# Eight normalisation scalings moved to ScalarE, two subtractions to GpSimd, and one store moved behind two others

### What is the reference?

```python
def _layernorm(x, axis=-1, eps=1e-05):
    m = jnp.mean(x, axis=axis, keepdims=True)
    v = jnp.var(x, axis=axis, keepdims=True)
    return (x - m) / jnp.sqrt(v + eps)

# attn: x is 4 x 1024 x 128 (float32), 16 heads of 8, 256 relative positions, causal softmax over
#   (q k^T + bias gathered from q rel_key^T) * scale, then out @ Wo + bo
# ffn: silu(x w1^T s1) * (x w2^T s2) -> gelu(h1) -> gelu(h2) -> w3, ternary weights, hidden 512
x = x + _layernorm(_L0_attn_ref(_layernorm(x), Wq, bq, Wk, bk, Wv, bv, Wo, bo, rel_key))
x = x + _layernorm(_L0_ffn_ref(_layernorm(x), ...))
return x
```

### What was edited?

ScalarE takes the eight `(x - mean) * rstd` operations of each batch, 128 x 128 each, behind its copies of q and k out of PSUM. GpSimd takes both remainders of the bound: the first ahead of a batch's three re-ordering copies, the second between the second copy and the third. SyncE issues the store of the bound's parts behind the stores of the high and mid parts instead of ahead of them.

```diff
 # sync, in batch(b)
-                if not first:
-                    shift(b - 1)
                 for part, made in enumerate((s_hi, s_mid, s_low)):
+                    if not first and part == 2:
+                        shift(b - 1)
 # gpsimd
+            def shift_rest(b):
+                pool.wait_ge(s_mhi, b * 2 + 1)
+                nc.gpsimd.tensor_tensor(m_rest[:, :], m_neg[:, :], m_parts[:, 0, :], ALU.subtract).then_inc(s_mr, 1)
+            def shift_low(b):
+                pool.wait_ge(s_mhi, b * 2 + 2)
+                nc.gpsimd.tensor_tensor(m_parts[:, 2, :], m_rest[:, :], m_parts[:, 1, :], ALU.subtract).then_inc(s_mr, 1)
             for b in range(B):
+                if b > 0:
+                    shift_rest(b - 1)
                 for part, (made, n) in enumerate(((s_hi, b * 2 + 1), (s_mid, b * 2 + 1), (s_low, b * 2 + 1))):
+                    if b > 0 and part == 2:
+                        shift_low(b - 1)
                     pool.wait_ge(made, n)
...
+            shift_rest(B - 1)
+            shift_low(B - 1)
 # vector: shift_rest and shift_low of every batch leave it, and in layernorm(b)
                 dve.wait_ge(s_std, b + 1)
+                if not first:
+                    dve.wait_ge(s_xh, b)
                 nc.vector.reciprocal(rstd[:, :], std[:, :]).then_inc(s_ln, 1)
...
-                dve.wait_ge(s_ln, b * LNS + 5)
-                if not first:
-                    dve.wait_ge(s_tr, b * 2)
-                for t in range(NB):
-                    last = nc.vector.tensor_scalar(xh[:, t, :], tile(t), rstd[:, t:t + 1], nmr[:, t:t + 1],
-                                                   ALU.mult, ALU.add)
-                last.then_inc(s_xh, 1)
 # scalar
+            def normalise(b, first):
...
+                act.wait_ge(s_ln, b * LNS + 5)
+                if not first:
+                    act.wait_ge(s_tr, b * 2)
+                for t in range(NB):
+                    last = nc.scalar.activation(xh[:, t, :], tile(t), ACT.Identity, scale=rstd[:, t:t + 1],
+                                                bias=nmr[:, t:t + 1])
+                last.then_inc(s_xh, 1)
 # scalar, in batch(b), behind the copy of k
                 if not last_batch:
+                    normalise(b + 1, False)
                     transposed(b + 1, False)
 # scalar, ahead of the loop
             root(0)
+            normalise(0, True)
             transposed(0, True)
```

More of the change, by code:

```diff
@@ L409, in gap @@
                                         axis=AX.X).then_inc(s_gap, 1)
[L411 to L417, removed]
             def batch(b, first, last_batch):
@@ L423, in batch @@
                     gap(b - 1)
-                if not first:
-                    shift_rest(b - 1)
                 dve.wait_ge(s_kf, b + 1)
@@ L456, in batch @@
                                         bv_b[:, :, :].rearrange("p n (g x) -> p g n x", g=BG), ALU.add).then_inc(s_vst, 1)
-                if not first:
-                    shift_low(b - 1)
                 dve.wait_ge(s_mid, b * 2 + 1)
@@ L484, in _ @@
             gap(B - 1)
-            shift_rest(B - 1)
             dve.wait_ge(s_gap, B)
@@ L491, in _ @@
             nc.vector.tensor_scalar(gap_any[:, :], gap_one[:, :], LIMIT, None, ALU.is_gt).then_inc(s_gap, 1)
-            shift_low(B - 1)
             dve.wait_ge(s_gsum, 1)
@@ L500, in root @@
                 nc.scalar.activation(std[:, :], var_e[:, :], ACT.Sqrt).then_inc(s_std, 1)
+            def normalise(b, first):
+                tile = lambda t: x_all[:, b * S + t * E:b * S + (t + 1) * E] if isinstance(b, int) \
+                    else x_all[:, bass.ds(b * S + t * E, E)]
+                act.wait_ge(s_ln, b * LNS + 5)
[5 more added lines that the diff above has]
+                last.then_inc(s_xh, 1)
             def transposed(b, first):
```

### What did one profiled run look like?

How to read it: one execution, slowest core, us unless ns; L and a number is a source line. 1 busy time by engine, 2 the same in 40 slices (tenths; PEclk the granted TensorE clock), 3 DMA queues, 4 the chain that set the end, 5 groups by cost and what they waited for, 6 DMA issues and landing times. The chain is left out here.

```text
span 803.7 us, 19151 instructions
## 1 busy us (share of the span) xinstructions
PE 652.4 (81%) x8080; PEld 476.3 (59%) x8080; DVE 560.3 (70%) x942; ACT 554.5 (69%) x663; POOL 291.1 (36%) x187
## 2 busy tenths in 40 slices
PE   0686636499999999999999999985379899898892
PEld 0333215367676676766857667665258678686681
DVE  7599954477778788787887778754634757768544
ACT  0255543398798988989888898883536867778572
POOL 8053335408054080631706227000170181351902
PEclk9878865599999999999999999997689999999997
DMA  3333384114224142131422314005200000000001
GB/s 62 82 117 123 122 224 93 30 31 100 65 55 118 32 102 82 52 102 32 121 63 63 91 32 123 2 3 177 72 2 2 0 1 1 1 26 2 1 27 53
DMA packets 38914, 49.91 MB, mean 62 GB/s; under 512 B 7330, under 2 KB 30450, under 8 KB 36402
## 3 DMA queue, kind: packets, MB, share of 16 engines
q1 hardware_dynamic: 38826, 48.66, 22.6%
HBM read 36.71 MB, written 11.94 MB: 61 GB/s over the span
## 5 line engine op out<-in xcount | busy, mean ns | idle before, releaser
L812 PE MATMUL p_s<-q_sb,k_sb 96*128 96x128 bf16 (+1 forms) x1600 | 171.0, 249 | 17.4 <-DVE probs L922 14.9
L996 ACT ACTIVATE probs<-p_s 128x1024 f32<-128x1024 f32 x160 | 156.2, 1017 | 16.6 <-DVE p_s L931 10.2
L996 ACT ACTIVATE probs<-probs 128x1024 f32<-128x1024 f32 x128 | 133.5, 1055 | 42.5 <-DVE probs L922 42.3
L856 PE MATMUL p_o<-probs,v_sb 128*32 128x128 f32 (+1 forms) x3200 | 157.2, 327 | 6.2 <-ACT probs L996 3.8
L812 PEld LDWEIGHTS p_s<-q_sb,k_sb 96*128 96x128 bf16 x1600 | 112.5, 100 | 76.2 <-issue 28.9
L775 POOL TENSOR_SCALAR_AFFINE_SELECT even_b<-even_b 128x2048 f32<-128x2048 f32 x32 | 75.4, 2357 | 219.5 <-ACT even_b L1007 219.5
L922 DVE TENSOR_TENSOR probs<-p_s,even_b 128x1024 f32<-128x1024 f32 x96 | 114.9, 1218 | 27.1 <-PE p_s L812 14.7
L856 PEld LDWEIGHTS p_o<-probs,v_sb 128*32 128x32 f32 x3200 | 83.7, 110 | 38.5 <-issue 8.1
L1425 PE MATMUL p_z<-hid_hi,h_hi 128*128 128x512 f32 x256 | 101.8, 398 | 1.8 <-POOL hid_lo L1341 1.8
L1428 PE MATMUL p_z<-hid_lo,h_hi 128*128 128x512 f32 x256 | 100.7, 393 | 0.0
L833 PE MATMUL p_s<-q_rows,rel_w 72*128 72x64 bf16 x2048 | 84.7, 197 | 18.5 <-DVE probs L922 8.7
(11 more groups left out here) (155 smaller groups left out, 941.8 us busy)
## 6 DMA issues: line engine op xcount, KB each, us to landing
k_sb<-k_dram SPq DMA_DIRECT2D x48, 192.0 KB
q_sb<-q_dram SPq DMA_DIRECT2D x16, 576.0 KB
q_rows<-qr_dram SPq DMA_DIRECT2D x42, 192.0 KB
x_all<-in_L_attn_x_dram SPq DMA_DIRECT2D x8, 512.0 KB, 4.2
q_dram<-q_parts SPq DMA_DIRECT2D x12, 256.0 KB, 3.2
k_dram<-k_parts SPq DMA_DIRECT2D x12, 256.0 KB, 3.4
qr_dram<-q_turned SPq DMA_DIRECT2D x12, 256.0 KB, 3.4
h_nat<-in_L_ffn_h_w_dram SPq DMA_DIRECT2D x2, 1024.0 KB, 9.6
```

The source lines that it names most:

```text
L812: last = nc.tensor.matmul(slot[:, c:c + n * BLK], k_sb[hg][:, h * S + j * BLK:h * S + (j + 1) * BLK], ap(q_sb[hg], at, [[HG * S, KROWS], [ ...
L856: last = nc.tensor.matmul(p_o[32 * h:32 * h + 32, at:at + blocks * BLK], v_sb[hg][:, j, h * 32:(h + 1) * 32], probs[n % PBUFS][:, h, col * ...
L996: nc.scalar.activation(to, got, ACT.Exp, scale=SCALE).then_inc(t_exp, 1)
```

### How fast was the old version?

| | |
|---|---|
| time, median of 3 runs | 805.19 us (803.17 to 805.85) |
| profiled execution, its own time | 805.46 us |
| span of the profiled execution | 803.7 us |
| busy in the span: PE, DVE, ACT, POOL | 81%, 70%, 69%, 36% |
| stage one, from the start to the issue of its last store | 121.88 us |
| first matmul of stage two | 126.46 us |
| busy from 55 to 76 us (21 us, the third pass of the batches): PE, DVE, ACT, POOL | 14.77, 20.34, 11.87, 6.83 us |
| granted TensorE clock in that stretch, share of full speed | 0.84 |
| from 95 to 123 us: DVE, ACT, POOL busy; mean busy share of the DMA engines | 17.83, 9.60, 7.98 us; 0.78 |

### Did it help?

The kernel now needs 0.88% more time.

The changed kernel takes 811.42 us (median of 7 runs, 808.87 to 814.47), the kernel before 804.39 us in runs of the same time: a ratio of 1.0088, 95% interval 1.006 to 1.0115, or 7.0 us more. The profiled execution of it took 812.51 us, its span 810.8 us, 7.1 us more than the 803.7 us of before. The loss arises in stage one: its last store is issued 8.2 us later, and the first matmul of stage two starts at 134.70 us where it started at 126.46; 1.1 us of the 8.2 is made good behind it. (A ratio in this document goes over all runs of both kernels; it can differ by up to 0.2% from the quotient of their medians.)

The account below looks back on a forecast made before the run. The prediction took stage one as a serial head whose end moves the kernel's end. It summed +2.6 us in the tail and -2 to +2 in front of it to +1.8, so 807.0 us, range 802.5 to 811.5.

Parts of the forecast that it names:

- Stage one is a serial head: Stage one to stage two: stage two starts only when the bound's last store has landed, so stage one's end moves the kernel's.
- Little of the 4.5 us that VectorE loses per pass is kept: Middle passes: eight scalings and two subtractions leave VectorE, about 4.5 us a pass, but little of it shortens the pass.
- the passes give 0 to 2 us together: Middle passes of stage one: all of them together were expected to gain 0 to 2 us.
- The eight scalings on ScalarE: Middle passes, behind ScalarE's copy of k: estimated at 1.3 to 1.9 us for all eight.
- about 1 us in the first pass and as before in the others: Transposes in the middle passes: about 1 us later in the first pass, roughly as before in the others.
- Most of ScalarE's 4.30 us wait for the k store goes: Last batch of stage one: earlier stores take away most of the 4.30 us that ScalarE waits for the k store.
- the loads start 1 to 3 us sooner: End of stage one: the earlier stores let the loads for stage two start 1 to 3 us sooner.
- The bound's third store: Last batch: the bound's store queues behind loads and six stores; ScalarE already waits 6.37 us, and its landing may hardly move.
- Two subtractions on GpSimd make the tail 2.6 us longer: Behind the landing of the bound's store: high part, remainder, mid part, remainder, 4.66 us before, become 2.6 us longer.
- The 2.51 in the forecast: GpSimd: time taken for a subtraction of 1024 elements a partition, 2.51 us, twice VectorE's.
- The sum: Whole kernel: +2.6 in the tail and -2 to +2 in front of it, given as +1.8 us, so 807.0 us.
- The way to a faster kernel: VectorE as limit: two middle passes 2 us shorter each, last batch 3 more, near 801 us; chance of faster 0.22.

### Why the time went up, and by more than was forecast

The main cause is the two subtractions moved to GpSimd. With the rest of the change left in and only these put back on VectorE, the kernel took 1.0024 times the time before (1.0008 to 1.0039) instead of 1.0088 (1.006 to 1.0115); with these alone moved it took 1.0049 (1.0034 to 1.0064). Over all eight combinations of the three parts, the subtractions cost 0.57% (4.6 us at 805 us), the scalings on ScalarE 0.33% (2.6 us), the place of the store of the bound's parts nothing that could be seen; each of these is good to about 0.16%, an estimate from the runs' intervals. So the subtractions are the larger part and the scalings a second one that is also clear of zero.

Point by point:

- *Stage one is a serial head, so its end moves the kernel's end.* This held: the first matmul of stage two comes 4.6 us behind the issue of the last store before and after; it came 8.2 us later, and the span grew by 7.1 us.
- *Little of the 4.5 us that VectorE loses per pass is kept, and the passes give 0 to 2 us together.* The first half held, and the second is the step that failed. The passes lost time: the last copy of q out of PSUM came at 100.00 us where it came at 93.33. Two terms were wrong. The eight scalings on ScalarE were put at 1.3 to 1.9 us, from the durations of long copies, and took 3.18 us. With them alone moved the transposes came 2.3, 3.0 and 2.7 us late, and in the whole change 3.0, 5.8 and 6.4, not about 1 us in the first pass and as before in the others. And the subtractions on GpSimd were counted only by their length and their place ahead of the third copy, not by what they do to VectorE. The first of them held up a 0.17 us operation of VectorE to 1.86 us in the second pass (0.56 in the third), on which the next scalings wait; the second took 3.10 us, not 2.51, and pushed the bound's store. With the subtractions alone moved, the scalings of the second pass came 1.5 us later, the bound's store of that pass 2.4 us, and the loads for stage two 2.3 us.
- *Most of ScalarE's 4.30 us wait for the k store goes, and the loads start 1 to 3 us sooner.* By itself the store's new place, behind the stores of the high and mid parts, did this: the loads came at 97.54 us, 2.7 us sooner. In the whole change the late passes used it up, and the loads came at 102.64, 2.4 us later. The same wait also hid the scalings where they were moved alone: the last copy of q was 3.3 us late, the loads 0.7 us.
- *The bound's third store (of the parts of the third batch) queues behind loads and six stores, and its landing may hardly move.* The queueing was right. With the store's place alone changed, the step that follows the landing came 20.8 us behind the loads' issue where it had been 16.9, and 1.1 us later in all, as forecast. In the whole change that step moved from 117.22 to 123.54 us, by 2.4 us of later loads and 4.0 us of queue; with 1.9 us of longer tail these are the 8.2 us. The 4.0 us are the price of the store's place, and the loads pay most of it back: they start 2.7 us sooner than with the store in front, in the whole change as with the store's place alone changed.
- *Two subtractions on GpSimd make the tail 2.6 us longer.* It grew by 1.9 us, from 4.66 to 6.55: with nothing beside them, each took 2.11 us. The 2.51 in the forecast was called a subtraction and is an addition, on 128 partitions where these have 16.

The sum was +1.8 us, 807.0 us. Its terms, 2.6 in the tail and -2 to +2 in front of it, have their middle at +2.6; the -0.8 that makes 1.8 of it was not derived. At their largest they give +4.6, and +7.0 was measured. So the measured 811.42 us lies inside the range, whose upper end was 811.5, by luck and not by its terms: the kernel before also ran 0.8 us faster beside it than the 805.19 us from which the forecast started. The direction came from the tail, which was seen; the size was missed because the passes were taken for a gain.

The way to a faster kernel, that VectorE is the limit of the passes and each gets 2 us shorter, did not come about in any kernel. With the scalings alone off VectorE (2.13 us a pass) the copies of q lay 20.1, 21.0 and 21.8 us apart, and with the two subtractions alone off it 19.1, 21.8 and 21.1, where they had lain 19.3, 20.4 and 19.8. What the passes would do if that work were simply left out was not tried. Nor was it shown whether the scalings' cost depends on the other two parts: the four values, 0.14 to 0.52%, agree within their intervals. The k store's wait, which hides them only where it is still there, speaks for it.

One more thing lies in the chain of a pass, and the eight kernels don't separate it from the parts: TensorE's granted clock. From the start of q's projection to the end of k's the three passes took 6.7, 5.6 and 5.1 us before, and 5.2, 5.3 and 6.7 with the scalings alone moved; from 80 to 92 us, in the third of them, the mean granted clock was 0.87 of full speed before and 0.62 there, between the two levels, 2.4 and 1.2 GHz. So in that kernel the first pass won back 1.6 us of the late transposes and the third lost 1.6 us more. With the subtractions alone moved the three came to 18.6 us where they were 17.4, 1.2 us of the 2.6 by which the last copy of q came later. In the whole change they were 17.7, so there the projections made only 0.3 of the 6.7 us. What moved the clock was not settled.

On the scalings, the Trainium skill's page "ScalarE: Activation LUTs", section "What ACT_TABLE_LOAD costs", gives 186 ns + 0.833 ns a column for an instruction with immediate scale and bias, 93 ns more for each per-partition pointer operand, and an overlap of 93 ns between neighbours. An estimate by that page is 186 + 107 + 2 x 93 = 479 ns for one scaling with its two pointers, and 386 ns from one to the next. The trace agrees: 478 ns each, and (3.18 - 0.48) / 7 = 0.386 us from one to the next.

On the held-up operation, the Trainium skill's page "SBUF — State Buffer", section "Who interferes with whom", says that a VectorE instruction with two SBUF inputs and a GpSimd instruction that reads SBUF exclude each other, for the whole instruction of whichever came first. The trace agrees: the VectorE operation that took 1.86 us has two SBUF inputs, started 0.28 us behind GpSimd's subtraction and ended 0.02 us after it. The other order is there too: GpSimd's second subtraction began at 71.54 us, while a VectorE subtraction that began at 70.90 ran to 72.65, and ended 1.99 us behind it; VectorE's next one, begun at 72.58, ended at 75.73, 1.09 us behind GpSimd's.

### What carries over to other kernels?

An engine that is always busy need not be the limit: before work is moved off it, look for the chain that closes the pass, here copy of k, scalings, transposes, projections, bound, and ask whether the work joins that chain on its new engine. The work moved to GpSimd was paid for three times here: by its own length (2.11 us where VectorE took 1.21), by what VectorE waited for meanwhile (1.86 us for a 0.17 us operation), and by what stood behind it in GpSimd's order (the bound's store, 2.4 us later). The store moved back in a busy queue freed what was now ahead of it (loads 2.7 us sooner) and delayed its own reader (by 1.1 us); count both from the same event, here the issue of the loads.

### What did the runs show of the hardware?

- Eight short activations did not cost what one long one did: eight of 128 x 128 with per-partition scale and bias took 3.18 us on ScalarE, one copy of 128 x 1024 1.05 us.
- GpSimd's subtraction of 16 x 1024 elements took 2.11 us alone and 3.10 us where VectorE's subtractions overlapped it; VectorE's took 1.21 us alone, on 16 partitions as on 128, and up to 3.15 us (128 x 1024) beside GpSimd's. The groups of the kernel after in stage one (busy us, mean ns | idle before, releaser) show the remainders on GpSimd and a VectorE subtraction whose mean was 1642 ns before:

```profile
L373 POOL TENSOR_TENSOR m_parts<-m_rest,m_parts 16x1024 bf16<-16x1024 f32 x4 | 11.4, 2852 | 1.2 <-ACT m_parts L517 1.2
L369 POOL TENSOR_TENSOR m_rest<-m_neg,m_parts 16x1024 f32<-16x1024 f32 x4 | 8.5, 2113 | 11.9 <-ACT m_parts L556 11.9
```

```profile
L459 DVE TENSOR_TENSOR k_parts<-k_rest,k_parts 128x1024 bf16<-128x1024 f32 x4 | 10.7, 2667 | 0.0
```

- The landing of a small store (96 KB) issued behind large loads on the same queue went by its distance from the loads and not from its own issue: with the store ahead of the batch's other stores, the step that waits for it came 16.9, 17.1, 16.6 and 16.5 us behind the loads' issue in four kernels, though it was issued 7.6 to 9.6 us behind them; with six stores of 256 KB between them it was 20.8, 20.6, 20.3 and 20.9 us.
